# Two transformer layers with linear and rotary attention and mixtures of experts: projecting a core's own queries and the value bias on the tensor engine, and reordering masks, norms and a last signal around it

## The chip, the cores and the metric

The kernel runs on the eight cores of one Trainium2 chip, one program for all, each core with its own inputs. Four sequences of 512 tokens go in; two cores share a sequence. Both compute layer 0 for the whole sequence, and in layer 1 each core finishes two of the four tiles of 128 tokens. The cores exchange nothing. The metric is the device time of the slowest core, in microseconds (us), as a median of runs.

Engines: PE is the tensor engine, DVE the vector engine, ACT the scalar engine, POOL the GpSimd engine, SP the queue that issues DMAs.

## What is computed

The reference, in short form (the helpers of the two attentions, and the experts in one line):

```python
x = x + _L0_attn_ref(_layernorm(x), ...)
x = x + _L0_ffn_ref(_layernorm(x), ...)
x = x + _L1_attn_ref(_layernorm(x), ...)
x = x + _L1_ffn_ref(_layernorm(x), ...)

def _L0_attn_ref(x, Wq, Wk, Wkg1, Wkg2, bkg2, Wv, Wg, bg, Wo):   # 8 heads, chunks of 128
    gkc = cumsum(gk);  qd = q * exp(gkc);  kd = k * exp(gkc[-1] - gkc)
    A = qd @ (k * exp(-gkc)).T
    o_intra = where(mask, A, 0.0) @ v            # within a chunk
    o_inter = qd @ S;  S = exp(gkc[-1]) * S + kd.T @ v   # state over chunks
    return (silu(g) * headnorm(o_intra + o_inter)) @ Wo
def _L1_attn_ref(x, rms_w, wq, bq, wk, bk, wv, bv, wo, bo):      # 16 heads of 16, causal
    xn = rms_norm(x, rms_w)
    q, k = apply_rope(xn @ wq + bq), apply_rope(xn @ wk + bk)
    v = xn @ wv + bv
    return softmax(causal(q @ k.T / 4)) @ v @ wo + bo + x
# experts: silu(x @ Wg) * (x @ Wu), weighted by a router, @ Wd; 8 experts in layer 0, 16 of 176 and a shared one in layer 1
```

## The kernel before

fp32 products are made of three passes in a rounded format (`mm3`, L69): a matrix is split into a high part, rounded by ACT or POOL, and a low part, the difference, by DVE or POOL; then high x high, high x low and low x high are summed. Every engine's program is written out by hand in order, and semaphores join them; nothing schedules. So an instruction stands exactly where the function of its engine has it, and what waits holds up all behind it on that engine. `keep_clock` (L76) issues matmuls whose result nobody reads ("fillers"), to keep PE busy through a wait.

The work goes through four stages. (1) `linear_attention` (L175): norm, projections, gates and decays, then per tile n of four the scores of eight heads (`scores(n)`, PE), their mask (`masked(n)`, DVE, a predicated copy from two PSUM banks that alternate with n, so scores(n) waits for mask n-2), the values (two calls of `values`), the turned keys (`ends_turned`), products kd x v for the state, `outputs(n)`, and after tiles 0 and 1 `variances(0)` of the squares that ACT makes (L307). ACT's order there is: silu of the gate, two roundings of expert chunks, `kd`, `v_sb` (waits for `v_psum`, the end of the second call of `values`), a table load, six roundings of expert chunks, the Square of outputs 0 and 1, then Ln and Exp of the variances. (2) `experts` (L594) with 16 chunks of 128 hidden columns: for each chunk PE makes gate and up products (`up`) four chunks ahead and the down product (`down`) into four PSUM tiles; weights stream through a ring of 8 slots, ACT rounding and POOL making the low part (`WeightStream.low`, L160), for which PE waits chunk by chunk. POOL works in this order (L1689 to L1699): low parts 0 to 5, a wait for the routing weights (`wx`), 6 and 7, then `split_rotary_weights` (the second attention's w, sel, wo; L1597 on), then 8 to 15. The expert result is added to x in two halves by DVE (`added`, L785), both behind the last down product. (3) `rotary_attention` (L1026): moments and norm in two halves f (transposes `transposed(f)` wait for `xr`), keys projected for both halves, queries for all 512 tokens of which a mask in the rotation table leaves the core's own 256, values with their bias added by DVE. Then per t of four (four heads each) keys and queries are stacked by a selection matmul (`keys_stacked`, `queries_stacked`), evicted by ACT (`k_stack`) and by ACT and DVE half each (`q_stack`, two heads each, except t=1, all on ACT), scores with a running maximum on DVE (`maxima`), and the weighted sum. (4) `experts` again on the two own tiles, a norm slot by slot (`moments`, `roots`, `normalised`), 25 chunks, one add at the end.

The lines of the change: masks at L430 to L442, PE's order at L564 to L577; `roots` and its calls L706 to L735; `added` L785 and `down` L810; fillers L843 and L1381; projections L1386 to L1402; `angled` L1247; `q_stacked` L1135 and L1267; the evictions of the values L1325; PE's order ahead of the first scores L1498 to L1517; the weights' load and split L1578.

## Time and profile before

| | |
|---|---|
| median of three runs | 253.49 us (252.67 to 253.5) |
| the profiled execution, its own time | 252.16 us |
| span of its slowest core, 1 | 250.0 us |
| spans of all cores | 247.7 to 250.0 us |
| PE busy | 230.7 us, 92% |
| PE loading weights | 185.0 us, 74% |
| DVE busy | 160.8 us, 64% |
| ACT busy | 126.5 us, 51% |
| POOL busy | 117.6 us, 47% |
| chain that ended last | PE 71%, DVE 16%, ACT 5% |

A timeline row has the start in us, the time in us, the engine, the line of the kernel, the operation, what it writes and reads, shapes and how many instructions it merges; behind it, in brackets, how long the engine was idle ahead of it and what ended the wait. Matmul times are modelled from start to end of one and overlap. A window row has the stretch and its length, then the busy time and count of PE, PEld, DVE, ACT and POOL, the granted clock of PE as a share of 2.4 GHz, the share of the DMA engines and GB/s.

### The profile page before, as it was taken

To read this page: it belongs to the slowest core of one execution; us is meant where nothing else is said; L and a number is where in the kernel's file an instruction comes from. 1 tells how busy PE (TensorE), PEld (TensorE's weight loads), DVE (VectorE), ACT (ScalarE), POOL (GpSimd) and SP (SyncE) were. 2 spreads that over 40 slices of the span, in tenths; PEclk is the share of its full clock that TensorE was granted. 3 is DMA by queue.
4 is the path that set the end of the run, shared out by engine and by line. 5 is a ranking of instruction groups with operands and counts; after the bars stand their busy time and mean duration, and the time that the engine had idled before them with its cause. 6 is when DMAs were issued, how large, how long until landed. Compare 5 with 4: busy or idle time off the path is not lost.

```text
span 250.0 us, 4614 instructions; the slowest of 8 cores (247.7 to 250.0 us)
## 1 busy us (share of the span) xinstructions
PE 230.7 (92%) x1650; PEld 185.0 (74%) x1650; DVE 160.8 (64%) x439; ACT 126.5 (51%) x251; POOL 117.6 (47%) x137
## 2 busy tenths in 40 slices
PE   7798998699999999999899999998978989999994
PEld 2587865487788888898579445564746989999983
DVE  2779777749673635356778778883385976555572
ACT  2579863243444444425351347757624547666341
POOL 7319860200997353549400358405331259998200
PEclk9799999799999999999999999999999999999998
DMA  5889000880023242427600000000029704660001
GB/s 144 265 275 305 30 3 0 272 243 3 0 63 126 67 126 66 127 63 185 195 0 0 0 3 1 0 4 1 3 67 260 242 1 125 185 191 9 3 0 42
DMA packets 10166, 23.07 MB, mean 92 GB/s; under 512 B 2080, under 2 KB 3616, under 8 KB 10016
## 3 DMA queue, kind: packets, MB, share of 16 engines
q1 hardware_dynamic: 10144, 22.79, 30.6%
q8 instruction: 13, 0.21, 0.3%
q14 instruction: 9, 0.07, 0.1%
HBM read 22.52 MB, written 0.26 MB: 91 GB/s over the span
## 4 chain that ended last, share of the span: by engine, by line
PE 71%; DVE 16%; ACT 5%; issue 3%; DMA 2%; POOL 1%; SPq 1%; DVEq 0%; ACTq 0%
PE psum L71 17%; PE psum L73 16%; PE psum L72 16%; PE psum L80 4%; PE psum L1433 3%; DMA con<-in_con 2%; PE psum L1471 2%; PE psum L1457 2%; DVE psum L1282 2%; PE psum L527 2%; DVE x_h_lo L768 1%; PE psum L1460 1%; DVE psum L778 1%; ACT a_q_stack L1140 1%; DVE x_xhat L715 1%
## 5 line engine op out<-in xcount | busy, mean ns | idle before, releaser
L164 POOL TENSOR_TENSOR ring_lo<-ring_raw,ring_hi 128x128 fp32r<-128x128 f32 (+2 forms) x96 | 83.1, 899 | 61.5 <-ACT ring_hi L158 27.8
L71 PE MATMUL psum<-x_xT_hi,ring_hi 128*128 128x256 f32 (+1 forms) x166 | 54.6, 329 | 0.8 <-POOL ring_lo L164 0.7
L72 PE MATMUL psum<-x_xT_lo,ring_hi 128*128 128x256 f32 (+1 forms) x166 | 53.8, 324 | 0.0
L73 PE MATMUL psum<-x_xT_hi,ring_lo 128*128 128x256 f32 (+1 forms) x166 | 53.8, 324 | 0.0
L744 DVE TENSOR_TENSOR x_gat<-psum,x_sil 128x256 f32<-128x256 f32 (+1 forms) x41 | 21.6, 528 | 36.2 <-PE psum L73 35.2
L664 ACT ACTIVATE x_sil<-psum 128x256 f32<-128x256 f32 (+1 forms) x41 | 19.0, 469 | 37.7 <-PE psum L73 37.7
L158 ACT ACTIVATE ring_hi<-ring_raw 128x768 fp32r<-128x768 f32 x41 | 33.9, 846 | 6.4 <-DMA ring_raw<-in_f 6.4
L71 PEld LDWEIGHTS psum<-x_xT_hi,ring_hi 128*128 128x128 f32 x166 | 31.5, 190 | 3.6 <-POOL ring_lo L164 0.9
L73 PEld LDWEIGHTS psum<-x_xT_hi,ring_lo 128*128 128x128 f32 x166 | 31.5, 190 | 2.8
L71 PE MATMUL psum<-ring_hi,x_h_hi 128*128 128x256 f32 x114 | 32.5, 285 | 0.8 <-DVE x_h_lo L768 0.7
L72 PEld LDWEIGHTS psum<-x_xT_lo,ring_hi 128*128 128x128 f32 x166 | 31.5, 190 | 2.2
L72 PE MATMUL psum<-ring_lo,x_h_hi 128*128 128x256 f32 x114 | 31.9, 280 | 0.0
L73 PE MATMUL psum<-ring_hi,x_h_lo 128*128 128x256 f32 x114 | 31.8, 279 | 0.0
L778 DVE TENSOR_TENSOR psum<-psum,x_gat 128x256 f32<-128x256 f32 (+1 forms) x38 | 20.5, 540 | 4.8 <-PE psum L871 2.9
L685 ACT ACTIVATE x_h_hi<-psum 128x256 fp32r<-128x256 f32 (+1 forms) x38 | 18.0, 474 | 10.2 <-DVE psum L778 10.2
L71 PEld LDWEIGHTS psum<-ring_hi,x_h_hi 128*128 128x128 f32 x114 | 21.4, 188 | 2.2 <-DVE x_h_lo L768 1.4
L72 PEld LDWEIGHTS psum<-ring_lo,x_h_hi 128*128 128x128 f32 x114 | 21.4, 188 | 0.5
L768 DVE TENSOR_TENSOR x_h_lo<-psum,x_h_hi 128x256 fp32r<-128x256 f32 (+1 forms) x38 | 20.1, 529 | 2.4 <-ACT x_h_hi L685 2.0
L73 PEld LDWEIGHTS psum<-ring_hi,x_h_lo 128*128 128x128 f32 x114 | 21.4, 188 | 0.0
L80 PE MATMUL psum<-conb 128*128 128x512 bf16 x80 | 20.2, 379 | 0.8 <-DVE x L790 0.8
L1282 DVE CUSTOM_DVE_ANT_0 psum<-psum,conb 128x512 f32<-128x512 f32 (+1 forms) x32 | 17.3, 579 | 2.3 <-PE psum L1433 2.3
L1152 ACT ACTIVATE a_prob<-psum 128x512 f32<-128x512 f32 x24 | 14.3, 599 | 8.0 <-PE psum L1460 7.8
(308 smaller groups left out, 404.9 us busy)
## 6 DMA issues: line engine op xcount, KB each, us to landing
ring_raw<-in_f SPq DMA_DIRECT2D x41, 384.0 KB, 4.0
l_rope<-in_rope SPq DMA_DIRECT2D x1, 1092.5 KB, 9.8
l_w_raw<-in_w SPq DMA_DIRECT2D x1, 768.0 KB, 4.3
con<-in_con SPq DMA_DIRECT2D x1, 528.5 KB, 8.1
x<-in_x SPq DMA_DIRECT2D x2, 256.0 KB, 3.4
a_w_raw<-in_w SPq DMA_DIRECT2D x1, 512.0 KB, 7.7
l_sel_raw<-in_stack SPq DMA_DIRECT2D x1, 512.0 KB, 5.9
l_wo_raw<-in_wo SPq DMA_DIRECT2D x1, 512.0 KB, 7.4
```

Of the source, the lines that this page charges most:

```text
L71: pe.matmul(out, w_hi, x_hi, start=first, stop=False, skip_group_check=True)
L72: pe.matmul(out, w_hi, x_lo, start=False, stop=False, skip_group_check=True)
L73: return pe.matmul(out, w_lo, x_hi, start=False, stop=last, skip_group_check=True)
L80: pe.matmul(unread, left, right, start=True, stop=True, skip_group_check=True)
L158: act.activation(self.of(c).hi[:, :], self.of(c).raw[:, :], ACT.Copy).then_inc(self.s["high"], 1)
L164: last = pool.tensor_tensor(self.of(c).lo[:, part], self.of(c).raw[:, part], self.of(c).hi[:, part].bitcast(f32), ALU.subtract)
L664: act.activation(sil[c % DEEP][:, :], gate_at(c), ACT.Silu).then_inc(s["silu"], 1)
L685: act.activation(h_hi[c % HB][:, :], h_of(c), ACT.Copy).then_inc(s["h_hi"], 1)
L744: dve.tensor_tensor(gat[c % NG][:, :], up_at(c), sil[c % DEEP][:, :], ALU.mult).then_inc(s["gated"], 1)
L768: dve.tensor_tensor(h_lo[c % HB][:, :], h_of(c), h_hi[c % HB][:, :].bitcast(f32), ALU.subtract).then_inc(s["h_lo"], 1)
L778: dve.tensor_tensor(h_of(c), weights, gat[c % NG][:, :], ALU.mult).then_inc(s["scaled"], 1)
L1282: last = dve.tensor_tensor_reduce(score, score, later, 1.0, -BIG, ALU.add, ALU.max, mx[:, slot, h:h + 1])
```

## The change

In the first attention the mask of tile 3 stands right behind the other three on DVE, and PE makes scores 1 and 2 ahead of the turned keys and of the second half of the values, and scores 3 ahead of kd x v. In the second norm of `experts` with two tiles (the last norm) both slots share one Newton step of the root; the fillers at the start of both `experts` follow one list, which gives the first expert stage four more. `down` signals half of the last chunk, and the first of two adds waits for that alone. In the second attention the norm has fewer fillers. The query weights are given twice, at column 0 for cores that own tiles 0 and 3, at 256 for those of 1 and 2, with zeros in the place of the other: each core adds both products over 256 columns (tiles picked with a step), so w has 1024 columns instead of 768, and the rotation table 512 fewer. The value bias is a product of ones and the bias (high and low part) into PSUM ahead of the values; ACT evicts them. Values 0 and 1 stand ahead of the stacked keys, 2 behind the stacked queries, 3 behind the second scores. Stacked queries of t=0 are made twice, so ACT and DVE read different banks at once; DVE scales its heads in one instruction.

```diff
-W1QA, W1KA, W1V, W1N = 0, 256, 512, 768
+W1Q, W1KA, W1V, W1N = (0, 256), 512, 768, 1024
...
-        masked(0)
-        masked(1)
-        masked(2)
+        for n in range(NT):
+            masked(n)
...
-        masked(3)
...
+        scores(1)
+        scores(2)
         ends_turned()
         values(range(CH, NT)).then_inc(s["v_psum"], 1)
-        scores(1)
-        scores(2)
+        scores(3)
         pe.wait_ge(s["kd"], 1)
         pe.wait_ge(s["v_sb"], 1)
         for n in range(NT - 1):
             last = pe.matmul(bank(7)[:, n * D:(n + 1) * D] if n < 2 else bank(6)[:, 0:D], kd[:, n, :], v_sb[:, n, :],
                              start=True, stop=True, skip_group_check=True)
         last.then_inc(s["kv_psum"], 1)
-        scores(3)
...
-        def roots(f):
-            of_half = tiles_of(f)
+        def roots(f, of_half):
...
         moments(0)
         if by_half:
-            roots(0)
+            roots(0, tiles_of(0))
             add_second(dve, 1)
             moments(1)
+            normalised(0)
+            roots(1, tiles_of(1))
         else:
             add_second(dve, 1)
-            roots(0)
-        normalised(0)
-        if not by_half:
             moments(1)
-        roots(1)
+            roots(1, slice(0, tiles))
+            normalised(0)
         normalised(1)
...
-        dve.wait_ge(stream.s["used"], first_chunk + chunks)
+        if part < parts - 1:
+            dve.wait_ge(s["half"], 1)
+        else:
+            dve.wait_ge(stream.s["used"], first_chunk + chunks)
...
+                if c == chunks - 1 and t == HT - 1:
+                    last.then_inc(s["half"], 1)
...
-        for f in range(2):
-            for step in ("stats", "var_eps", "rstd0"):
-                pe.wait_ge(s[step], f + 1)
-                if f == 0 or not by_half:
-                    keep_clock(pe, bank(5), *spare)
-            if f == 1 and by_half:
-                keep_clock(pe, bank(5), *spare, 1)
-            transposed(f)
+        steps = [(step, f, 2) for f in range(2) for step in ("stats", "var_eps", "rstd0")]
+        for step, f, times in steps[:5]:
+            pe.wait_ge(s[step], f + 1)
+            keep_clock(pe, bank(5), *spare, times)
+        transposed(0)
+        pe.wait_ge(s["rstd0"], 2)
+        keep_clock(pe, bank(5), *spare, 1)
+        transposed(1)
...
         def q_stacked(t):
             act.wait_ge(s["qs_psum"], t + 1)
-            if t == 0:
-                act.wait_ge(s["qs_dve"], 1)
             for hh in range(on_act(t)):
-                last = act.activation(q_stack[t % 3][:, hh, :], q_bank(t)[:, 0:TQ], ACT.Copy, scale=head(hh))
+                last = act.activation(q_stack[t % 3][:, hh, :], (bank(3) if t == 0 else q_bank(t))[:, 0:TQ], ACT.Copy, scale=head(hh))
             last.then_inc(s["qs_act"], 1)
...
+        def values(m):
+            act.wait_ge(s["v_psum"], m + 1)
+            act.activation(vs[:, 2 * m:2 * m + 2, :, 0:DH1], v_bank(m).rearrange("p (i h v) -> p i h v", i=2, h=H1), ACT.Copy).then_inc(s["v_sb"], 1)
+
+        act.wait_ge(ready["pad"], 1)
         k_stacked(0)
         q_stacked(0)
+        values(0)
         k_stacked(1)
+        values(1)
         q_stacked(1)
...
-        step(dve.tensor_tensor(qa[:, :], qa[:, :], qb[:, :], ALU.add))
-        by_slot = qa[:, :].rearrange("p (s j t) -> p s j t", s=NS, j=per_slot)
-        dve.tensor_tensor(qrot[:, :].rearrange("p (s t) -> p s t", s=NS), by_slot[:, :, 0, :], by_slot[:, :, 1, :], ALU.add).then_inc(s["q_rot"], 1)
+        dve.tensor_tensor(qrot[:, :], qa[:, :], qb[:, :], ALU.add).then_inc(s["q_rot"], 1)
...
-            for hh in range(on_act(t), HPT):
-                last = dve.tensor_scalar(q_stack[t % 3][:, hh, :], q_bank(t)[:, 0:TQ], head(hh), None, ALU.mult)
-            last.then_inc(s["qs_dve"], 1)
+            heads = HPT - on_act(t)
+            dve.tensor_tensor(q_stack[t % 3][:, on_act(t):, :], q_bank(t)[:, 0:TQ].unsqueeze(1).broadcast_to([P, heads, TQ]),
+                              rope[:, R_HEAD + on_act(t):R_HEAD + HPT].unsqueeze(2).broadcast_to([P, heads, TQ]), ALU.mult).then_inc(s["qs_dve"], 1)
...
-            for step, times in (("stats", 3), ("var_eps", 5), ("rstd0", 4)):
+            for step, times in (("stats", 3), ("var_eps", 4), ("rstd0", 3 - 2 * f)):
...
-        project(bank(4), W1QA, of(0))
         pe.wait_ge(s["xT_lo"], 2)
         for m in range(2):
             project(bank(2 + m), W1KA + m * P, of(1)).then_inc(s["k_psum"], 1)
-        project(bank(4), W1QA, of(1)).then_inc(s["q_psum"], 1)
-        project(bank(5), W1QA + P, slice(0, T)).then_inc(s["q_psum"], 1)
-        for i in range(NT):
+
+        own_hi, own_lo = ([xT[:, k, :].rearrange("p (i t) -> p i t", t=P) for k in range(KC)] for xT in (xT_hi, xT_lo))
+        for m in range(2):
+            for o, tiles in enumerate(TILE_STEP):
+                for k in range(KC):
+                    col = W1Q[o] + m * P
+                    last = mm3(pe, bank(4 + m)[:, 0:TQ], w.hi[:, k, col:col + P], w.lo[:, k, col:col + P], own_hi[k][:, tiles, :], own_lo[k][:, tiles, :],
+                               (o, k) == (0, 0), (o, k) == (len(OWN) - 1, KC - 1))
+            last.then_inc(s["q_psum"], 1)
+
+        def values(i):
+            out, tt = v_bank(i // 2)[:, (i % 2) * D:(i % 2 + 1) * D], slice(i * P, (i + 1) * P)
+            pe.matmul(out, ones[:, :], bv_hi[:, :], start=True, stop=False, skip_group_check=True)
+            pe.matmul(out, ones[:, :], bv_lo[:, :], start=False, stop=False, skip_group_check=True)
             for k in range(KC):
-                tt = slice(i * P, (i + 1) * P)
-                last = mm3(pe, v_bank(i // 2)[:, (i % 2) * D:(i % 2 + 1) * D], xT_hi[:, k, tt], xT_lo[:, k, tt],
-                           w.hi[:, k, W1V:W1V + D], w.lo[:, k, W1V:W1V + D], k == 0, k == KC - 1)
+                last = mm3(pe, out, xT_hi[:, k, tt], xT_lo[:, k, tt], w.hi[:, k, W1V:W1V + D], w.lo[:, k, W1V:W1V + D], False, k == KC - 1)
...
+            if t == 0:
+                stacked(t, 0, qrot_hi, qrot_lo, TQ, bank(3))
...
+        pe.wait_ge(ready["bv"], 1)
+        values(0)
+        values(1)
         pe.wait_ge(ready["sel"], 1)
         pe.wait_ge(s["rot_lo"], 1)
-        keep_clock(pe, bank(3), *spare, 4)
+        keys_stacked(0)
+        keep_clock(pe, bank(2), *spare, 1)
         pe.wait_ge(s["rot_lo"], 2)
-        keys_stacked(0)
         queries_stacked(0)
-        keep_clock(pe, bank(3), *spare, 3)
-        pe.wait_ge(s["ks"], 1)
-        keep_clock(pe, bank(3), *spare, 3)
-        pe.wait_ge(s["qs_dve"], 1)
-        keep_clock(pe, bank(3), *spare, 2)
+        values(2)
         for m in range(NU):
             scores(0, m)
-            if m >= 1:
+            if m == 1:
+                values(3)
+                keys_stacked(1)
+            elif m >= 2:
                 keep_clock(pe, bank(4), *spare, 2)
-            if m == 1:
-                keys_stacked(1)
             if m == 3:
                 queries_stacked(1)
...
+        pool.wait_ge(s["small"], 48)
+        pool.tensor_copy(ones[:, :], con[0:1, C_TRI:C_TRI + P])
+        pool.tensor_copy(bv_hi[:, :], rows[0:1, 0:D]).then_inc(s["bv_hi"], 1)
+        pool.wait_ge(s["bv_hi"], 1)
+        pool.tensor_tensor(bv_lo[:, :], rows[0:1, 0:D], bv_hi[:, :].bitcast(f32), ALU.subtract).then_inc(s["bv"], 1)
...
+    queries = np.concatenate([even(q), odd(q)], 1)
+    w1 = [by_rows(np.concatenate([queries if own == tiles else np.zeros_like(queries) for own in OWN] + [even(k), odd(k), a["L1_attn_wv"]], 1))
+          for tiles in OWN]
...
```

Where instructions moved, engine by engine, as the two programs have them. PE in the first attention, from the scores of tile 0 to the outputs (L527, in the changed file L525, are scores, L512/L510 the turned keys, L574/L573 kd x v). Before:

```order
L527 MATMUL psum<-a_qd,a_kn 128x128 x8
...
L512 MATMUL psum<-con,a_kdT 128x128 x4
...
L527 MATMUL psum<-a_qd,a_kn 128x128 x16
L574 MATMUL psum<-a_v_sb,a_kd 128x256 x3
L527 MATMUL psum<-a_qd,a_kn 128x128 x8
L543 MATMUL psum<-a_at,a_v_sb 32x128 x8
```

And now:

```order
L525 MATMUL psum<-a_qd,a_kn 128x128 x8
...
L525 MATMUL psum<-a_qd,a_kn 128x128 x16
L510 MATMUL psum<-con,a_kdT 128x128 x4
...
L525 MATMUL psum<-a_qd,a_kn 128x128 x8
L573 MATMUL psum<-a_v_sb,a_kd 128x256 x3
L541 MATMUL psum<-a_at,a_v_sb 32x128 x8
```

The two left-out stretches are twelve matmuls of values each; the second now has two groups of scores more ahead of it. POOL in the first expert stage, from the low parts of chunks 5, 6 and 7 to those of 8 to 15:

```order
 L164 TENSOR_TENSOR ring_lo<-ring_raw,ring_hi 128x768 x3
-L115 CAST l_w_hi<-l_w_raw 128x1536
-L117 TENSOR_TENSOR l_w_lo<-l_w_raw,l_w_hi 128x1536
-L1600 CAST l_sel<-l_sel_raw 128x2048
+L115 CAST l_w_hi<-l_w_raw 128x2048
+L117 TENSOR_TENSOR l_w_lo<-l_w_raw,l_w_hi 128x2048
+L1610 CAST l_sel<-l_sel_raw 128x2048
 L115 CAST l_wo_hi<-l_wo_raw 128x1024
 L117 TENSOR_TENSOR l_wo_lo<-l_wo_raw,l_wo_hi 128x1024
+L1614 CAST l_ones<-con 1x128
+L1615 CAST l_bv_hi<-l_rows 1x256
+L1617 TENSOR_TENSOR l_bv_lo<-l_rows,l_bv_hi 1x256
```

The second attention's w is a third larger, and three instructions on one partition came behind its wo, ahead of chunk 8. PE in the second attention, behind the projections, up to the second scores (L1409 and L1410, now L1416 and L1417, stack keys or queries, L1433, now L1442, are scores, L80 fillers, L1405 and L1406 the bias). Before:

```order
L80 MATMUL psum<-conb 128x512 x4
L1409 MATMUL psum<-a_krot_hi,l_sel 128x512
L1410 MATMUL psum<-a_krot_lo,l_sel 128x512
L1409 MATMUL psum<-a_qrot_hi,l_sel 128x256
L1410 MATMUL psum<-a_qrot_lo,l_sel 128x256
L80 MATMUL psum<-conb 128x512 x8
L1433 MATMUL psum<-a_k_stack,a_q_stack 128x512 x2
L80 MATMUL psum<-conb 128x512 x2
L1409 MATMUL psum<-a_krot_hi,l_sel 128x512
```

And now, without the values' own matmuls:

```order
L1416 MATMUL psum<-a_krot_hi,l_sel 128x512
L1417 MATMUL psum<-a_krot_lo,l_sel 128x512
L80 MATMUL psum<-conb 128x512
L1416 MATMUL psum<-a_qrot_hi,l_sel 128x256
L1417 MATMUL psum<-a_qrot_lo,l_sel 128x256
...
L1405 MATMUL psum<-l_bv_hi,l_ones 128x256
...
L1442 MATMUL psum<-a_k_stack,a_q_stack 128x512 x2
L1405 MATMUL psum<-l_bv_hi,l_ones 128x256
...
L1416 MATMUL psum<-a_krot_hi,l_sel 128x512
```

Eleven of twelve fillers ahead of the first scores are gone, and values of tiles 2 and 3 stand in their place and between the scores.

## Rows read from the trace of the kernel before

**Rows 1.** The page, busy tenths of PE in 40 slices of 6.25 us
```profile
PE   7798998699999999999899999998978989999994
```
**Rows 2.** Span and granted clock by core: core 4
```profile
core 4: 248.6 us, clock 0.992
```
**Rows 3.** Windows, 47.4 to 50.5 us: core 1, then core 4 (clock behind POOL)
```profile
47.40:50.50 3.10, 3.10 (x16) 2.40 (x16) 1.46 (x4) 0.60 (x1) 1.44 (x1) 0.50 1.08 335
...
47.40:50.50 3.10, 2.83 (x24) 2.38 (x22) 1.64 (x4) 1.16 (x2) 1.64 (x1) 1.00 0.97 250
```
**Rows 4.** Timeline of PE, core 1: start, us, operation [idle before, releaser]
```profile
45.76 0.66 PE L825 MATMUL psum<-con,x_xhat 128*128 128x128 f32 x4 [1.86 <-DVE x_xhat L715]
```
**Rows 5.** Timeline of ACT in the first attention
```profile
25.62 1.02 ACT L301 ACTIVATE a_v_sb<-psum 128x1024 f32<-128x1024 f32 x1 [0.82 <-PE psum L73]
...
27.96 4.52 ACT L158 ACTIVATE ring_hi<-ring_raw 128x768 fp32r<-128x768 f32 x6
32.38 0.58 ACT L307 ACTIVATE a_sq<-psum 128x512 f32<-128x512 f32 x1
```
**Rows 6.** Timeline of PE there: turned keys, scores 1 and 2, variances
```profile
23.56 0.60 PE L512 MATMUL psum<-con,a_kdT 128*128 128x128 f32 x4
...
25.51 2.06 PE L527 MATMUL psum<-a_qd,a_kn 64*128 64x128 f32 x32
...
33.09 1.13 PE L550 MATMUL psum<-a_sq,con 128*128 128x256 f32 x4
```
**Rows 7.** Timeline of DVE there: the first mask
```profile
23.34 1.35 DVE L413 COPY_PREDICATED a_at<-con,psum 128x1024 f32<-128x1024 uint32 x1
```
**Rows 8.** Timeline of POOL in the first expert stage
```profile
62.10 3.64 POOL L164 TENSOR_TENSOR ring_lo<-ring_raw,ring_hi 128x768 fp32r<-128x768 f32 x2 [13.27 <-DVE x_wx L762]
65.68 1.47 POOL L115 CAST l_w_hi<-l_w_raw 128x1536 fp32r<-128x1536 f32 x1
67.23 3.52 POOL L117 TENSOR_TENSOR l_w_lo<-l_w_raw,l_w_hi 128x1536 fp32r<-128x1536 f32 x1
...
73.65 2.41 POOL L117 TENSOR_TENSOR l_wo_lo<-l_wo_raw,l_wo_hi 128x1024 fp32r<-128x1024 f32 x1
76.02 1.86 POOL L164 TENSOR_TENSOR ring_lo<-ring_raw,ring_hi 128x768 fp32r<-128x768 f32 x1
```
**Rows 9.** Timeline of PE there: the first matmul of expert chunk 8
```profile
78.36 0.39 PE L71 MATMUL psum<-x_xT_hi,ring_hi 128*128 128x512 f32 x1
```
**Rows 10.** Timeline of PE in the second attention, up to scores of t=1
```profile
124.94 3.19 PE L80 MATMUL psum<-conb 128*128 128x512 bf16 x14
127.96 0.60 PE L1371 MATMUL psum<-con,a_xr 128*128 128x128 f32 x4
...
130.24 0.28 PE L71 MATMUL psum<-a_xT_hi,l_w_hi 128*128 128x256 f32 x1
...
130.94 0.28 PE L71 MATMUL psum<-a_xT_hi,l_w_hi 128*128 128x256 f32 x1
...
141.11 0.73 PE L1433 MATMUL psum<-a_k_stack,a_q_stack 128*128 128x512 f32 x2
...
146.01 0.80 PE L1433 MATMUL psum<-a_k_stack,a_q_stack 128*128 128x512 f32 x2 [0.30 <-ACT a_q_stack L1140]
```
**Rows 11.** Timeline of DVE there: first add, second xr, second xT_lo
```profile
120.36 0.69 DVE L790 TENSOR_TENSOR x<-x,psum 128x512 f32<-128x512 f32 x1 [1.83 <-PE psum L73]
...
126.57 0.73 DVE L1222 TENSOR_SCALAR a_xr<-x,a_mv,a_roots 128x256 f32<-128x256 f32 x2
...
129.47 0.88 DVE L1228 SCALAR_TENSOR_TENSOR a_xT_lo<-psum,l_cols,a_xT_hi 128x256 fp32r<-128x256 f32 x2 [0.73 <-ACT a_xT_hi L1122]
```
**Rows 12.** Timeline of ACT there: the first stacked queries
```profile
140.22 0.84 ACT L1140 ACTIVATE a_q_stack<-psum,l_rope 128x256 fp32r<-128x256 f32 x2 [0.52 <-DVE a_q_stack L1272]
```
**Rows 13.** Timeline of DVE in the last norm: second add, second statistics
```profile
184.55 0.42 DVE L1364 TENSOR_TENSOR xo<-xo,psum 128x256 f32<-128x256 f32 x1
...
186.00 0.42 DVE L697 BATCH_NORM_STATS2 x_st<-xo 128x6 f32<-128x256 f32 x1
```

More of the change, by code:

```diff
@@ L1030, in sb @@
         return ctx.enter_context(nc.sbuf_tensor(f"a1_{name}", shape, dt))
-    w, wo, sel, rope, cols, rows, vs, mparts, ready = weights
+    w, wo, sel, rope, cols, rows, (ones, bv_hi, bv_lo), vs, mparts, ready = weights
     st, mv = sb("st", [P, NT, 6]), sb("mv", [P, NT, 2])
@@ L1325, in vector @@
         q_stacked(0)
-        dve.wait_ge(ready["pad"], 1)
-        for m in range(2):
-            dve.wait_ge(s["v_psum"], m + 1)
-            for i in range(2):
-                last = dve.tensor_tensor(vs[:, 2 * m + i, :, 0:DH1], v_bank(m)[:, i * D:(i + 1) * D].rearrange("p (h v) -> p h v", h=H1),
-                                         rows[:, 0:D].rearrange("p (h v) -> p h v", h=H1), ALU.add)
-        last.then_inc(s["v_sb"], 1)
         for m in range(NU):
@@ L1451, in keys @@
             if t == 0 and u == 2:
-                pe.wait_ge(s["v_sb"], 1)
+                pe.wait_ge(s["v_sb"], 2)
             if NU * t + u >= KEY_BANKS:
@@ L1575, in rotary_attention, with load_rotary @@
     return {"gpsimd": gpsimd, "scalar": scalar, "vector": vector, "tensor": tensor, "added": added}
-def load_rotary(nc, outer, between, temporary, kept, dram):
-    s = sems(nc, kept, "l1", "small w_in w_hi w wo_in wo_hi wo sel_in sel pad")
+def load_rotary(nc, outer, between, temporary, kept, con, dram):
+    s = sems(nc, kept, "l1", "small w_in w_hi w wo_in wo_hi wo sel_in sel pad bv_hi bv")
     w, wo = Pair(nc, outer, "l1_w", [P, KC, W1N]), Pair(nc, outer, "l1_wo", [P, NST, D])
@@ L1607, in pads @@
         pool.memset(vs[:, :, :, DH1:DH1 + 1], 1.0).then_inc(s["pad"], 1)
-    return (w, wo, sel, rope, cols, rows, vs, mparts, s), sync, gpsimd, pads
+    return (w, wo, sel, rope, cols, rows, (ones, bv_hi, bv_lo), vs, mparts, s), sync, gpsimd, pads
 def build(nc, dram, out):
@@ L1860 @@
     for core in range(NCORES):
-        own = dict(host, **of_core[core % shares])
+        own = dict(host, **of_core[core % shares], w1=w1[core % shares])
         own["x"] = a["L0_attn_x"][core // shares]
```

29 lines of the change are left out of this document (15 added, 14 removed).

## The prediction

> **What bounds the kernel now.** I first read spans and clocks by core, since the slowest core is the time: core 1 ends at 250.0 us (cores 0 and 5 look like it), core 4, the slowest of the other five, at 248.6 [rows 2]. The profiled execution took 252.16 us for a span of 250.0; the median of the three runs, 253.49, lies 1.33 above it. I work on the profiled execution and add the difference to the median. The windows then show what sets core 1 apart: from 47.4 to 50.5 us its TensorE was granted 0.50 of 2.4 GHz, i.e. 1.2 GHz, while core 4, at the same place in the program, kept 1.00 [rows 3]. Ahead of it PE had idled 1.86 us [rows 4].
>
> The chain of waits says PE for 71% of the span. That is true of the two expert stages (47 to 118 and 189 to 247 us), where PE has hardly a gap (its slices read 9 from 50 to 110 us [rows 1]). In between, the chain alternates between engines, and a share of busy time tells nothing; there I read each engine's timeline for the instruction that ends a wait last. The reader should see three such places: ACT's row ahead of the Square in the first attention [rows 5], POOL's row ahead of expert chunk 8 [rows 8, 9], and PE's row of matmuls and evictions up to the first scores of the second attention [rows 10 to 12].
>
> **First attention.** Two groups of scores (8 matmuls each) move ahead of the turned keys and the second half of the values. On PE nothing is added. But ACT waits for those values: its eviction of v_sb at 25.62 waited for PE 0.82 us, and behind it stand, without any gap, a table load, six roundings of chunks (4.52) and the Square at 32.38 [rows 5]. Two groups of scores take 2.06 us, of which 0.07 overlaps what follows [rows 6]: 1.99. The second group now also waits for the first mask, which ends at 23.34+1.35 = 24.69 [rows 7], while PE is there at 23.56+1.00 = 24.56: 0.15 to 0.2 with the signal. So v_psum and all of ACT's row come 2.15 later. The Square is what the variance matmuls wait for: they start at 33.09, 0.13 after it ends [rows 5, 6]; from there lv, rs, y and the projection follow one another. The mask of tile 3, the thing moved forward on DVE, was done in time before (outputs(3) came behind the variances on PE). Cost: **+2.1**. Ends: 0 if something else absorbs it (I see no idle time of ACT between v_sb and Square that could), +2.3.
>
> **Query weights on POOL.** w1 grows from 1536 to 2048 columns. POOL rounds and splits it in the middle of a row without gaps that begins when the routing weights are ready (62.10) and ends with the low part of chunk 8 at 76.02+1.86 = 77.88 [rows 8]. PE takes that chunk up at 78.36 [rows 9]: 0.48 of slack, some 0.45 after the signal. The cast takes 1.47 for 1536 columns, so at most 0.49 more; the subtraction 2.41 for 1024 and 3.52 for 1536, so 1.11 more [rows 8]. The three new instructions on one partition (casts of 128 and 256 elements, a subtraction of 256) have no row. Lower end 0, if one partition costs nothing; upper end as with 128 partitions: 0.12+0.25+0.59 by proportion plus 0.1 each for start and signal, 1.3. I take 1.0, nearer to the upper, since the rows that are nearest in elements are full-width. In sum 2.6, minus 0.45: PE stands still for **+2.15** (1.15 to 2.45). PE is full before and behind [rows 1], so nothing gives it back.
> The Trainium skill (GPSIMD Engine Reference, "Elementwise — side-by-side cycle accounting") gives 4497 ns for a two-input operation of 2048 fp32 elements; from 3.52 that is 0.98 more instead of 1.11, and the stall 2.02 instead of 2.15. The same page's dispatch section says that each core works on its own 16 partitions of every instruction, by which the three small ones cost their upper end and the stall is 2.45.
>
> **Half signal and fewer filler matmuls.** The first add of the expert result (120.36) waited for all 12 last matmuls [rows 11]; half of them are now enough, 6 x 0.117 = 0.70 earlier (0.117: 130.24 to 130.94 is six matmuls [rows 10]). DVE's chain to the second xr, which ended at 126.57+0.73 = 127.30 [rows 11], then ends at 126.60. PE's transposes came at 127.96, behind 14 fillers (3.19) [rows 10]; with 10 left, 0.9 less, and two gone ahead of the first transposes too, PE is there first and waits for xr: 126.66, **-1.30**. (The second add still waits for everything, but is wanted only behind the first moments.)
>
> **Own queries.** 24 matmuls of 256 columns replace 12 of 256 and 6 of 512: the same columns. But the first 6 stood ahead of the second half of the keys (130.24 to 130.94 [rows 10]); without them that half starts when its xT_lo is ready. That ended at 129.47+0.88 = 130.35 [rows 11] and moves by the same -1.30 as the transposes, so with the signal PE starts at 129.10: -1.84. From 130.50 PE is the bound: 24 x 0.117 = 2.81, values 0 and 1 with their bias 16 x 0.117 = 1.87, keys stacked 0.57, a filler 0.25, four matmuls of stacked queries 0.57 and drain 0.10: 136.67. DVE is ready by then: its products shrink to 256 columns and two adds to one, so its query low part ends near 135.4. Then ACT's two evictions (0.84, which before came after DVE's two, 140.22 [rows 12]) and the signal: first scores at 137.57 against 141.11 [rows 10], -3.54. The eight bias matmuls contract one row only; no row of the trace shows such a one. Ends: nothing, or twice a full one; I take the 0.117 of the full ones with their 256 columns. Six of them lie on the path, so that is 0.7 either way.
> From the first scores to those of t=1 it was 4.90 (141.11 to 146.01). Now values(3), 8 x 0.117 = 0.94, stands in there, minus two fillers with their switch 0.45: +0.45. At 146.01 the gain is **-3.1**, the -1.30 contained. values(2), the values' evictions, now on ACT, and the four adds of DVE that they replace lie beside that. Ends, with the bias matmuls: -2.4 and -3.8. DVE's query stacking of t=2 and 3, one instruction instead of two, is hidden by PE's own work there: 0.
>
> **Last norm.** The second slot's statistics started at 186.00, behind the first slot's root and xhat, though its add was done at 184.97 [rows 13]. Now they start at once, 0.99 earlier, but both xhat come behind one root, and PE has a filler and the first transposes ahead of the second: 0.33+0.25. **-0.4** (0 to -0.7). The chain of routing behind it starts earlier by as much. The half signal does not touch the last stage, which adds in one part.
>
> **Clock at 47 us.** Four more fillers stand in the idle stretch of [rows 4]; transposes wait for xhat anyway, so they cost 0. If they hold the clock up, core 1 saves half of 3.10 less the 0.27 that core 4 idles there: **-1.3** on cores 0, 1 and 5 alone [rows 3], which then are level with core 4 (250.0-1.3 = 248.7, against 248.6).
>
> **Sum.** Every core: +2.1 +2.15 -3.1 -0.4 = +0.75. Slowest core: -1.3 +0.75 = -0.55. That makes 251.6 for an execution like the profiled one and **253.0** for the median, 0.2% less. A measurement of this kernel can tell about 0.5%, 1.27 us, from no change.
>
> **Rivals.**
> (1) One of the two losses isn't there: the values come early enough for ACT, or POOL's new work fits its slack. For it: the slack is only inferred from one order of events, and the one-partition operations may be nearly free. Against: both waits stand in the trace on every number they need, and the w1 part alone exceeds the slack by 1.15. It gives -0.55-2.1 = -2.65: 250.8.
> (2) The clock falls at the new gap. PE would stand still 2.15 us at 78 us, longer than the 1.86 after which core 1 fell and core 4 did not [rows 3, 4]. If one of eight cores falls to 1.2 GHz for about the 3.1 us seen here, in a stage where PE is full, it loses 1.55: +1.0, 254.5, and with the upper end of POOL's work +1.3, 254.8: slower than before. It decides from a stall as long as that earlier gap on; against it speaks that PE is full on both sides of this one, and was not there. The Trainium skill (TensorE: Matmul & The Clock Gate, "HAM oscillation — how this bites in real kernels") ties such a fall to the wait between bursts of matmuls.
> (3) The fillers do not hold the clock at 47 us: +0.75 instead of -0.55, 254.2, no change to the measurement.
>
> **How the numbers follow.** My case 0.58, rival (1) 0.2, (2) 0.14, (3) 0.08. In my case the ends of the terms leave some 1.3 to either side, so a fifth of it is faster by over 1.27 and a twentieth slower. Faster: 0.12+0.19 = 0.31. Slower: 0.03, half of (2), 0.07, and 0.02 of (3): 0.12. Same: 0.57. The range reaches down to rival (1) and up to (2): 250.6 to 254.8.
>
> **What would show it.** In the changed kernel: ACT's v_sb near 27.8 and the Square near 34.5; a wait of PE of about 2 us for ring_lo at chunk 8, with POOL's low part ending near 80.5 (on that core's own clock); the distance from the first add of x to the first scores down from 20.75 to about 17.9; in the last norm the statistics of slot 1 right behind its add; clock 1.00 behind 47 us on all cores. I am wrong if the Square does not move, if PE does not wait at chunk 8, or if the second attention's gain is eaten before t=0.

## The result and the profile after

The changed kernel takes 255.87 us (median) against 253.5 of the kernel before on the same chip: the ratio is **1.010** (95% interval 1.0063 to 1.0136), slower by 1.0%, some 2.5 us. One of its four executions, at 271.96, ran in a slow state in which the cores of one die were granted 0.81 to 0.85 of the clock; the ratio leaves it out. I had forecast 0.2% faster, at 253.0, and gave "slower" 0.12.

In the profiled execution (255.03 us, span 252.8) core 7 is the slowest. Its page, PE and its clock in 40 slices of 6.3 us, and from the costliest groups the row of PE's first matmul of a product (busy, mean ns of one, idle time ahead of it and what ended it):

```profile
PE   7598987799996999999899998998987989999994
...
PEclk9999999999999799999999999999999999999999
...
L71 PE MATMUL psum<-x_xT_hi,ring_hi 128*128 128x256 f32 (+1 forms) x166 | 55.1, 332 | 3.0 <-POOL ring_lo L164 3.0
```

PE's row, full from 50 to 110 us before [rows 1], has a hole (the digit 6) in the slice from 76 us. Its clock shows a 7 in the next slice. The hole has a name: POOL's `ring_lo`. The spans by core:

```profile
core 4: 251.3 us, clock 0.993
...
core 7: 252.8 us, clock 0.993
```

and the windows from 82 to 85 us, core 4 and then core 7 (the granted clock stands behind POOL's busy time):

```profile
82.00:85.00 3.00, 3.00 (x14) 2.46 (x15) 0.03 (x1) 1.44 (x3) 1.61 (x1) 1.00 0.13 53
...
82.00:85.00 3.00, 3.00 (x9) 2.34 (x9) 0.00 (x0) 0.77 (x2) 1.49 (x1) 0.56 0.04 12
```

The fall to 1.2 GHz that cores 0, 1 and 5 had at 47 us [rows 3] is gone on all eight. Cores 1, 5 and 7 fall behind the new wait instead. What such a fall costs can be read: from the first matmul of chunk 8 to the second transposes of the second attention it is 48.64 to 48.67 us on the five cores that kept the clock and 50.09 to 50.23 on the three that did not, **1.5 us**.

For the rest I use core 4, the only one whose clock fell at the same places in both executions. Its start, which the change does not touch, was 0.22 shorter in the second one; the first line of the table sets that apart. The starts, in us:

| instruction (line before, after) | before | after | delay so far | change of it | forecast |
|---|---|---|---|---|---|
| scores of tile 0 (L527, L525) | 21.14 | 20.92 | -0.22 | -0.22 | 0 |
| variances, first attention (L550, L548) | 33.29 | 35.36 | 2.07 | +2.29 | +2.1 |
| last down product, first expert stage (L71) | 117.61 | 122.19 | 4.58 | +2.51 | +2.15 |
| second transposes, second attention (L1371, L1370) | 126.98 | 130.50 | 3.52 | -1.06 | -1.30 |
| first scores (L1433, L1442) | 140.11 | 142.59 | 2.48 | -1.04 | -2.24 |
| second scores | 145.00 | 148.26 | 3.26 | +0.78 | +0.45 |
| last experts, first matmul | 189.01 | 191.69 | 2.68 | -0.58 | -0.4 |
| end | 248.6 | 251.3 | 2.7 | 0 | 0 |

Counted from the scores of tile 0, the variances come at 14.43 to 14.44 on all eight cores, against 12.14 to 12.15 before.

Both losses are there, each a little above its forecast. Of the gain that should have paid for them more than half is missing: 1.32 instead of 3.09 from the last down product to the second scores. The rows behind it, first ACT in the first attention, which answer to [rows 5]:

```profile
27.98 1.02 ACT L301 ACTIVATE a_v_sb<-psum 128x1024 f32<-128x1024 f32 x1 [0.83 <-PE psum L73]
...
30.31 4.51 ACT L158 ACTIVATE ring_hi<-ring_raw 128x768 fp32r<-128x768 f32 x6
34.73 0.57 ACT L307 ACTIVATE a_sq<-psum 128x512 f32<-128x512 f32 x1
```

and PE there, from the outputs of tile 1 to the variances, which stood without a wait before [rows 6]:

```profile
33.80 0.64 PE L541 MATMUL psum<-a_at,a_v_sb 128*32 128x128 f32 x16
35.36 1.13 PE L548 MATMUL psum<-a_sq,con 128*128 128x256 f32 x4 [0.92 <-ACT a_sq L307]
```

POOL in the first expert stage [rows 8], and PE around its first matmul of chunk 8 [rows 9]:

```profile
66.77 1.90 POOL L115 CAST l_w_hi<-l_w_raw 128x2048 fp32r<-128x2048 f32 x1
68.75 4.63 POOL L117 TENSOR_TENSOR l_w_lo<-l_w_raw,l_w_hi 128x2048 fp32r<-128x2048 f32 x1
...
78.63 0.28 POOL L1614 CAST l_ones<-con 1x128 fp32r<-1x128 f32 x1
78.86 0.39 POOL L1615 CAST l_bv_hi<-l_rows 1x256 fp32r<-1x256 f32 x1
79.33 0.71 POOL L1617 TENSOR_TENSOR l_bv_lo<-l_rows,l_bv_hi 1x256 fp32r<-1x256 f32 x1
80.02 3.59 POOL L164 TENSOR_TENSOR ring_lo<-ring_raw,ring_hi 128x768 fp32r<-128x768 f32 x2
```
```profile
79.33 0.27 PE L73 MATMUL psum<-ring_hi,x_h_lo 128*128 128x256 f32 x1
81.86 0.50 PE L71 MATMUL psum<-x_xT_hi,ring_hi 128*128 128x512 f32 x1 [2.25 <-POOL ring_lo L164]
82.20 0.40 PE L72 MATMUL psum<-x_xT_lo,ring_hi 128*128 128x512 f32 x1
```

The wait is 2.23 to 2.27 on all eight cores. It is counted from the end of the matmul ahead of it. The two starts are 2.53 apart, where before they were 0.11 apart (77.27 and 77.38 on core 4), and the next start comes after 0.34 instead of 0.23. Together that is 2.53 lost, in the table 2.51. The subtraction of 2048 columns takes 4.63, the 1.11 more of my sum; the three instructions on one partition take 1.39 from the first's start to the next chunk's.

PE in the second attention, which answers to [rows 10]: the fillers, the second transposes, then the first tile of values with its two bias matmuls (its fourth and fifth full matmul left out) and the first of the second tile, and the scores:

```profile
127.94 2.32 PE L80 MATMUL psum<-conb 128*128 128x512 bf16 x10
130.50 0.66 PE L1370 MATMUL psum<-con,a_xr 128*128 128x128 f32 x4 [0.24 <-DVE a_xr L1230]
...
137.48 0.38 PE L1405 MATMUL psum<-l_bv_hi,l_ones 1*128 1x256 f32 x1
137.71 0.28 PE L1406 MATMUL psum<-l_bv_lo,l_ones 1*128 1x256 f32 x1
137.91 0.39 PE L71 MATMUL psum<-l_w_hi,a_xT_hi 128*128 128x256 f32 x1
138.14 0.28 PE L72 MATMUL psum<-l_w_lo,a_xT_hi 128*128 128x256 f32 x1
138.25 0.28 PE L73 MATMUL psum<-l_w_hi,a_xT_lo 128*128 128x256 f32 x1
...
138.62 0.28 PE L73 MATMUL psum<-l_w_hi,a_xT_lo 128*128 128x256 f32 x1
138.82 0.38 PE L1405 MATMUL psum<-l_bv_hi,l_ones 1*128 1x256 f32 x1
...
142.59 0.63 PE L1442 MATMUL psum<-a_k_stack,a_q_stack 128*128 128x512 f32 x2
...
148.26 0.80 PE L1442 MATMUL psum<-a_k_stack,a_q_stack 128*128 128x512 f32 x2 [0.29 <-ACT a_q_stack L1141]
```

Matmuls are pipelined, so their price is the distance of two starts. It is 0.117 between full ones (those that contract 128 rows), but 0.23, 0.20 and 0.23 behind the two bias matmuls and the first full one, and 0.20 from the last full one to the next bias matmul. A tile's eight matmuls take 1.34 instead of 0.94.

### The profile page after: what moved, and what is told of

Read it like the earlier page. It is cut to its first block, busy times and chain, and to the rows that moved or that the text cites. A ratio compares the mean times of both kernels' runs of the same rounds, so it can differ in the third digit from the quotient of the medians.

```text
span 252.8 us, 4606 instructions; the slowest of 8 cores (251.3 to 252.8 us)
## 1 busy us (share of the span) xinstructions
PE 230.2 (91%) x1650; PEld 184.0 (73%) x1650; DVE 158.7 (63%) x428; ACT 127.0 (50%) x253; POOL 120.3 (48%) x140
## 4 chain that ended last, share of the span: by engine, by line
PE 55%; DVE 21%; POOL 8%; ACT 8%; issue 4%; DMA 3%; SPq 1%; DVEq 0%; ACTq 0%
PE psum L71 14%; PE psum L73 12%; PE psum L72 12%; POOL ring_lo L164 3%; DMA con<-in_con 3%; PE psum L1442 2%; PE psum L1480 2%; ACT ring_hi L158 2%; PE psum L1466 2%; DVE psum L1288 2%; POOL l_w_lo L117 2%; PE psum L525 1%; PE psum L80 1%; DVE x_gat L741 1%; DVE x_h_lo L765 1%
## 5 line engine op out<-in xcount | busy, mean ns | idle before, releaser
L71 PE MATMUL psum<-x_xT_hi,ring_hi 128*128 128x256 f32 (+1 forms) x166 | 55.1, 332 | 3.0 <-POOL ring_lo L164 3.0
L71 PEld LDWEIGHTS psum<-x_xT_hi,ring_hi 128*128 128x128 f32 x166 | 31.6, 190 | 6.0 <-POOL ring_lo L164 3.4
L71 PE MATMUL psum<-ring_hi,x_h_hi 128*128 128x256 f32 x114 | 32.5, 285 | 0.8 <-DVE x_h_lo L765 0.7
L683 ACT ACTIVATE x_h_hi<-psum 128x256 fp32r<-128x256 f32 (+1 forms) x38 | 17.9, 472 | 10.3 <-DVE psum L775 10.3
L71 PEld LDWEIGHTS psum<-ring_hi,x_h_hi 128*128 128x128 f32 x114 | 21.4, 188 | 2.2 <-DVE x_h_lo L765 1.4
L80 PE MATMUL psum<-conb 128*128 128x512 bf16 x64 | 16.7, 379 | 0.8 <-DVE x_st L695 0.7
```

Source lines behind the costliest of these rows:

```text
L71: pe.matmul(out, w_hi, x_hi, start=first, stop=False, skip_group_check=True)
L80: pe.matmul(unread, left, right, start=True, stop=True, skip_group_check=True)
L683: act.activation(h_hi[c % HB][:, :], h_of(c), ACT.Copy).then_inc(s["h_hi"], 1)
```

## The experiments

Twelve kernels, each timed against the kernel before in five rounds (the four one-row matmuls in a row in three); ratios are to the kernel before. My theory by then: +2.0 from the first attention and +2.25 from POOL add up in the end; the wait at chunk 8 brings the clock down; and bias matmuls of one row ate the second attention's gain. Rivals are named in each expectation.

**First attention put back.** PE's and DVE's order as before:

```diff
-        scores(1)
-        scores(2)
         ends_turned()
         values(range(CH, NT)).then_inc(s["v_psum"], 1)
-        scores(3)
+        scores(1)
+        scores(2)
```

with scores(3) back behind the kd x v products and masked(3) behind the states.

> The changed kernel with the first attention's order on PE and DVE put back. If moving two groups of scores ahead of the second half of the values costs what I said, the eviction of v_sb, the Square and the variance matmuls come 2.0 to 2.2 us earlier on every core, PE's wait at chunk 8 stays 2.25, and the time is 2.0 below the changed kernel: ratio to the kernel before 1.002 (changed: 1.010). If the first attention is hidden by something later (rival), the variances move and the end does not: 1.010.

Ratio 1.0038 (1.0021 to 1.0055). Counted from the scores of tile 0, the variances come at 12.14 to 12.16 on all cores, as in the kernel before and 2.29 ahead of the changed one. The wait at chunk 8 stays 2.23 to 2.27. The gain by the ratios is 1.6 us, under the 2.0 expected, but the two intervals leave room for 2.3. In the profiled execution four cores fall behind chunk 8 instead of three, and the three slowest of them had fallen at the start too; in that of the changed kernel no core fell at both places. The first attention's cost reaches the end.

**POOL takes chunks 8 and 9 earlier.**

```diff
         pool.tensor_copy(sel[:, :], sel_raw[:, :]).then_inc(s["sel"], 1)
+        low(RING)
         pool.wait_ge(s["wo_in"], 16)
         wo.split(pool, s["wo_hi"], 1, s["wo"])
+        low(RING + 1)
         pool.wait_ge(s["small"], 48)
...
-                split_rotary_weights(pool)
-                for c in range(RING, CH0):
+                split_rotary_weights(pool, lambda c: stream.low(pool, c))
+                for c in range(RING + 2, CH0):
```

> The changed kernel with POOL's low parts of chunks 8 and 9 moved ahead, behind the selection's cast and behind wo; nothing is left out. If the wait of 2.25 us at chunk 8 is POOL's row alone, it is gone (under 0.3), and if the fall of the clock behind it on cores 1, 5 and 7 is due to that wait, no core falls to 1.2 GHz between 75 and 90 us: 2.25 on each core and some 0.6 more on the slowest, ratio 0.998 to 1.000. If the fall has another cause, it stays on some cores and only 2.25 is gained: 1.001. If ACT's high part of chunk 8 is the real bound, the wait stays and the ratio is 1.010.

Ratio 0.9975 (0.9959 to 0.9991): 3.2 us below the changed kernel, slightly more than expected. POOL's low part of chunk 8 on core 4, and PE's first matmul of it, now without a wait:

```profile
75.72 1.84 POOL L164 TENSOR_TENSOR ring_lo<-ring_raw,ring_hi 128x768 fp32r<-128x768 f32 x1 [0.26 <-ACT ring_hi L158]
```
```profile
79.69 0.39 PE L71 MATMUL psum<-x_xT_hi,ring_hi 128*128 128x512 f32 x1
```

No core falls there. From the variances to the stage's last L71 it is what it was before, 85.47 on core 4 (85.48 before, 88.00 in the changed kernel), so POOL's row had cost all of the 2.5. The wait of 0.26 for ACT shows that POOL could not take the chunk any earlier.

**Both.**

> Both edits together. If the two costs add up (my theory), 2.0 + 2.25 + 0.6 = 4.9 below the changed kernel: ratio 0.990 to 0.992, faster than the kernel before by what the second attention and the last norm give. If one hides the other, 0.998.

Ratio 0.9882 (0.9857 to 0.9908), 5.5 us below the changed kernel: the two costs add up. It is more than the 4.9 expected; with the sizes of the trace the sum is 2.3 + 2.5 + 0.6 = 5.4.

**The bias with 128 rows.** The identity in the place of one row of ones, and the bias on all partitions:

```diff
-    ones, bv_hi, bv_lo = (outer.enter_context(nc.sbuf_tensor(f"l1_{k}", [1, m], f32r)) for k, m in (("ones", P), ("bv_hi", D), ("bv_lo", D)))
+    ones, bv_hi, bv_lo = (outer.enter_context(nc.sbuf_tensor(f"l1_{k}", [P, m], f32r)) for k, m in (("ones", P), ("bv_hi", D), ("bv_lo", D)))
...
-        pool.tensor_copy(ones[:, :], con[0:1, C_TRI:C_TRI + P])
-        pool.tensor_copy(bv_hi[:, :], rows[0:1, 0:D])
+        pool.tensor_copy(ones[:, :], con[:, C_ID:C_ID + P])
+        pool.tensor_copy(bv_hi[:, :], rows[:, 0:D])
```

and bv_lo likewise.

> The changed kernel with the value bias multiplied by a 128x128 identity, all 128 rows of it, in the place of a single row of ones: the same number of matmuls, instructions and columns. If matmuls that contract one row are what made the values of a tile 1.34 us long where eight full ones would be 0.94, PE's values shrink by 0.3 to 0.4 for each tile, and the second scores come 0.9 to 1.2 earlier: ratio 1.005 to 1.006. If a price of the two additional instructions in themselves, whatever their rows, is behind it (rival), the values stay at 1.34 and the ratio at 1.010.

Ratio 1.0057 (1.0035 to 1.008). PE on core 1, the same place as above:

```profile
137.47 0.28 PE L1405 MATMUL psum<-l_bv_hi,l_ones 128*128 128x256 f32 x1
137.59 0.28 PE L1406 MATMUL psum<-l_bv_lo,l_ones 128*128 128x256 f32 x1
137.70 0.28 PE L71 MATMUL psum<-l_w_hi,a_xT_hi 128*128 128x256 f32 x1
...
138.42 0.28 PE L1405 MATMUL psum<-l_bv_hi,l_ones 128*128 128x256 f32 x1
```

The distances are 0.12, and a tile takes 0.95. From the second transposes to the second scores core 4 now takes 16.45, against 17.76 in the changed kernel and 18.02 before: the edit of the queries, values and evictions is worth 1.57 us, where I forecast 1.79 and the changed kernel showed 0.26. POOL's three instructions take about as long on 128 partitions (0.29, 0.40 and 0.72, against 0.28, 0.39 and 0.71 on one): the wait at chunk 8 is 2.26 to 2.29.

**Four one-row matmuls in a row.** Is it each such matmul, or the change from 128 rows to one and back?

```diff
+        bias(0)
+        bias(1)
         values(0)
         values(1)
```

where values() of tiles 0 and 1 no longer issues its own pair, and tile 1's first bias matmul goes without the start flag.

> The changed kernel with the one-row bias matmuls of tiles 0 and 1 issued as four in a row, ahead of both tiles' values; same matmuls otherwise. Now each of a pair and each of the two matmuls at its edges starts 0.09 to 0.11 late, 0.40 for a tile. If it is the change between one row and 128 rows that costs, about 0.2 to 0.3 of the 2.59 from the first bias matmul to the stacked keys is saved; if every one-row matmul takes about 0.2 of itself (rival), at most 0.2 is. The end moves by under 0.3: ratio 1.009 to 1.010 either way, so it is read in the trace.

PE on core 4, the four and the first two behind them:

```profile
138.13 0.38 PE L1405 MATMUL psum<-l_bv_hi,l_ones 1*128 1x256 f32 x1
138.36 0.28 PE L1406 MATMUL psum<-l_bv_lo,l_ones 1*128 1x256 f32 x1
138.47 0.28 PE L1405 MATMUL psum<-l_bv_hi,l_ones 1*128 1x256 f32 x1
138.60 0.27 PE L1406 MATMUL psum<-l_bv_lo,l_ones 1*128 1x256 f32 x1
138.80 0.39 PE L71 MATMUL psum<-l_w_hi,a_xT_hi 128*128 128x256 f32 x1
139.02 0.28 PE L72 MATMUL psum<-l_w_lo,a_xT_hi 128*128 128x256 f32 x1
```

From the first bias matmul to the stacked keys it is 2.21 instead of 2.59. The starts within the four are 0.11 and 0.13 apart, like those of full ones. The excess stands at the two changes, in sum 0.40 whether two or four stand between them. So it is the change of rows that costs, all of it: 0.38 is saved, more than I expected. The ratio, 1.0099 (1.0067 to 1.0132), is too coarse to show 0.4 us.

**Fillers in the wait at chunk 8.** Nine filler matmuls into the bank that the product writes next. For that the wait for the low part goes behind the wait for the bank:

```diff
-            pe.wait_ge(stream.s["low"], first_chunk + c + 1)
...
+            if first_chunk + c == RING and name == "gate_psum":
+                keep_clock(pe, out, *spare, 9)
+            pe.wait_ge(stream.s["low"], first_chunk + c + 1)
```

> The changed kernel, POOL's row untouched, with nine filler matmuls of 512 columns (9 x 0.227 = 2.04 us) on PE where it waits 2.25 us for the low part of chunk 8. If it is PE's standing still that lets the clock fall there, no core falls to 1.2 GHz between 75 and 90 us though chunk 8 is as late as before: the slowest core gains about 0.6 to 1.0, the others nothing, ratio 1.006 to 1.008. If the fall comes from something else there (rival: the load of the transfers or of POOL), three of eight cores fall as before and the ratio stays 1.010.

PE on core 4 (one of the nine is missing in the trace):

```profile
79.89 1.89 PE L80 MATMUL psum<-conb 128*128 128x512 bf16 x8
82.08 0.50 PE L71 MATMUL psum<-x_xT_hi,ring_hi 128*128 128x512 f32 x1 [0.30 <-POOL ring_lo L164]
```

Ratio 1.0079 (1.0056 to 1.0102). Chunk 8 is as late as in the changed kernel (46.51 behind the variances, against 46.50), POOL's row is the same, and no core falls, where 18 of 40 did in the five kernels with the unfilled wait. So it is PE's standing still that lets the clock fall.

**The four fillers at 47 us alone, on the kernel before.**

```diff
-        for f in range(2):
-            for step in ("stats", "var_eps", "rstd0"):
-                pe.wait_ge(s[step], f + 1)
-                if f == 0 or not by_half:
-                    keep_clock(pe, bank(5), *spare)
-            if f == 1 and by_half:
-                keep_clock(pe, bank(5), *spare, 1)
-            transposed(f)
+        steps = [(step, f, 2) for f in range(2) for step in ("stats", "var_eps", "rstd0")]
+        for step, f, times in steps[:5]:
+            pe.wait_ge(s[step], f + 1)
+            keep_clock(pe, bank(5), *spare, times)
+        transposed(0)
+        pe.wait_ge(s["rstd0"], 2)
+        keep_clock(pe, bank(5), *spare, 1)
+        transposed(1)
```

The same list serves the last norm. There it leaves one filler between the two slots' transposes, where six stood.

> The kernel before with only the four more filler matmuls ahead of the first expert norm's transposes. If they hold the clock, no core falls to 1.2 GHz at 47 us, where cores 0, 1 and 5 fell before: the slowest core ends at 248.5 to 248.8 instead of 250.0, ratio 0.994 to 0.996. If the fall at 47 us is chance, unmoved by fillers, 1.000.

Ratio 0.9951 (0.9935 to 0.9968), slowest core 248.9 instead of 250.0, no fall at 47 us. From the second scores to the last experts' first matmul it stays 43.97 to 43.99. The four fillers on core 4:

```profile
43.35 1.09 PE L80 MATMUL psum<-conb 128*128 128x512 bf16 x4 [0.72 <-DVE x_st L697]
```

**Half signal and fewer fillers alone, on the kernel before.** The signal after half of the last chunk's matmuls, and the fewer fillers in the second attention's norm.

> The kernel before with only the signal after half of the last chunk's matmuls and the fewer fillers in the second attention's norm. My prediction says 1.30 us for the second transposes of that norm, the changed kernel showed about 1.06 (126.98 to 130.50 on core 4 against 4.58 of delay at the last expert chunk): ratio 0.995 to 0.996. Behind them, the first 6 query matmuls still stand ahead of the keys. If PE's fillers were not what bounded it (rival), 1.000.

Ratio 0.9953 (0.9932 to 0.9973). From the first add to the second transposes core 4 takes 7.22, against 7.60 before and 7.23 in the changed kernel; with the 0.69 by which that add itself comes earlier, 1.06 to 1.07 us are gained.

**One root step alone, on the kernel before.** DVE's part of the last norm, without PE's:

```diff
-            roots(0)
-        normalised(0)
-        if not by_half:
             moments(1)
-        roots(1)
+            roots(1, slice(0, tiles))
+            normalised(0)
```

> The kernel before with only the last norm's one root step. My prediction says 0.4 us earlier (0 to 0.7), the changed kernel showed 0.57 on core 4: ratio 0.997 to 0.999. If both slots' xhat behind one root delay PE's first transposes more than the second gains (rival), 1.000 to 1.002.

Ratio 1.0026 (1.0006 to 1.0046), slower, where I had expected faster. From the second scores to the last experts' first matmul it is 44.52 instead of 43.99. PE on core 4 shows why:

```profile
188.10 0.44 PE L824 MATMUL psum<-con,x_xhat 128*128 128x128 f32 x2 [1.57 <-DVE x_xhat L714]
188.38 1.46 PE L80 MATMUL psum<-conb 128*128 128x512 bf16 x6
189.67 0.38 PE L824 MATMUL psum<-con,x_xhat 128*128 128x128 f32 x2
```

Six fillers stand between the two slots' transposes. While the second slot had its own root behind the first, they filled a wait; now its xhat is ready, and they are the wait.

**Root step and filler places together, on the kernel before.** The one root step and the list of fillers of the experiment at 47 us, in one kernel.

> The kernel before with the last norm's one root step and the new places of PE's fillers, at 47 us and in the last norm. With the root step alone the way from the second scores to the last experts' first chunk was 44.52 instead of 43.99 (0.53 longer), with the fillers alone 43.99, in the changed kernel 43.44. If six fillers between the two slots' transposes are what made the root step alone slower, it is 43.44 here, 0.55 below the kernel before, and the clock stays up at 47 us: ratio 0.992 to 0.994. If the 43.44 came from the second attention's other edits (rival), 44.0 or more and 0.995 to 0.997.

Ratio 0.9928 (0.9902 to 0.9954), and the same way is 43.42 to 43.46 on all cores, as in the changed kernel, where PE shows one filler there:

```profile
189.62 0.44 PE L827 MATMUL psum<-con,x_xhat 128*128 128x128 f32 x2 [0.71 <-DVE x_xhat L712]
189.89 0.38 PE L80 MATMUL psum<-conb 128*128 128x512 bf16 x1
190.11 0.38 PE L827 MATMUL psum<-con,x_xhat 128*128 128x128 f32 x2
```

**Three of ACT's roundings moved.** The changed order of the first attention, with `high` of chunks 5, 6 and 7 at the end of ACT's part:

```diff
-        for c in range(EARLY, RING):
+        for c in range(EARLY, RING - 3):
             stream.high(act, c)
...
         high(1)
+        for c in range(RING - 3, RING):
+            stream.high(act, c)
```

> The changed kernel with its order on PE and DVE, and only three of ACT's six roundings (3 x 0.75 = 2.26 us) moved from ahead of the first Square to behind the last work of the first attention. If the late values cost 2 us because ACT's row stands between them and the Square, the Square comes some 1.4 us earlier, at 33.2 on core 4 (PE's outputs end about there and bound it then), the variances with it, and the ratio is 1.004 to 1.006. If PE's own later outputs were the cause (rival), the variances stay at 35.4 and the ratio at 1.010.

Ratio 1.0087 (1.0059 to 1.0116), where I had expected 1.004 to 1.006. ACT's Square and PE's outputs and variances on core 4:

```profile
33.53 0.60 ACT L307 ACTIVATE a_sq<-psum 128x512 f32<-128x512 f32 x1 [0.67 <-PE psum L543]
```
```profile
34.04 0.65 PE L543 MATMUL psum<-a_at,a_v_sb 128*32 128x128 f32 x16
34.61 1.13 PE L550 MATMUL psum<-a_sq,con 128*128 128x256 f32 x4
```

The scores of tile 0 start at 21.16 here and at 20.92 in the changed kernel. Counted from them, on every core, the Square is 1.43 earlier (12.38 instead of 13.81), as expected, but the variances only 0.98 (13.46 instead of 14.44). They now start without a wait right behind PE's outputs, and those hang on the late values too, by way of v_sb, the kd x v products and DVE's kv and states (PE waits 0.69 for the first of them). ACT's row carries 0.98 of the 2.29. The other 1.31 is on a second way that I had not named.

**The three repairs together:** old first attention, early chunks 8 and 9, bias with 128 rows.

> The changed kernel with three repairs: the first attention in its old order, POOL's low parts of chunks 8 and 9 early, the bias by full-row matmuls. If the parts add up: 0.988 of the first two together, less 1.2 us for the third: 0.983 to 0.985. If the third is hidden once the others are gone, 0.988.

248.17 us, ratio 0.9823 (0.9796 to 0.985): faster than both kernels, 1.8% below the one before, and slightly better than expected.

## Why the prediction was wrong

The slowest core was to gain 0.55 and lost 2.77 (250.04 to 252.81). Of the 3.3 us between, 2.1 are terms of the sum, 1.5 of them own queries, values and bias. Another 1.7 are the clock: it was to give 1.3 back, but core 1 had lost only 1.2 at 47 us, and core 7 now loses 1.6 at chunk 8. Start and end, which the change does not touch, were 0.5 shorter on core 7. One of the signs that I had named came half true: the gain of the second attention is eaten before t=0. From the first add to the first scores core 4 takes 19.32, against 20.73 before and the 17.9 of the forecast.

- **First attention, +2.1:** measured +2.29. The mechanism was half of it: ACT's row ahead of the Square did bound the variances, but PE's own way, 1.31 later than before, ended only 0.98 ahead of it. I called ACT's the only one because its rows stood without a gap.
- **POOL, +2.15:** the wait is 2.25, and by the starts of the matmuls the stage is 2.51 longer. The mechanism is right. What was too small is the term of the three instructions on one partition: 1.0 in the sum, 1.39 measured. The Trainium skill's rule (GPSIMD Engine Reference, "Instruction dispatch"), that each core works on its own 16 partitions, put them at their upper end, 1.3; the trace agrees: 1.39 us, and about as long with 128 partitions. The Trainium skill's figure for a two-input operation of 2048 elements (same page, "Elementwise — side-by-side cycle accounting"), 4497 ns, is 0.13 under the 4.63 measured; the measurement decides.
- **Half signal, -1.30:** measured -1.06, and as much by itself. The first add comes 0.69 earlier, as forecast, but DVE's chain from it to the second xr is 0.23 longer: one TENSOR_SCALAR behind the first moments takes 0.42 instead of 0.17. Why, stays open.
- **Own queries, values and bias:** this is the step that failed. "I take the 0.117 of the full ones" priced a matmul by its columns. It holds for the matmul and not for the change of rows ahead of and behind it: 0.40 a tile. With 128 rows the same stretch gains 1.57 of the forecast 1.79; as it stands 0.26. My bounds (nothing to twice a full one) allowed +0.7. (In the sum, 0.94 less 0.45 is 0.49 and not 0.45, which changes nothing.) The measured shortfall is 1.5, and 1.3 of it goes with the 128 rows. It falls on all four tiles, of which I had put three on the path: values(2), put beside ACT's evictions, now ends at the scores' start. The own queries and the evictions were run only together, so the remaining 0.2 is not assigned. The Trainium skill (TensorEngine Tiling (Array Packing), "Key Properties") says that changing the tiling mode drains the engine. The trace agrees if one-row matmuls run in another mode than full ones, which no row shows; it was the rule to weigh, and I did not.
- **Last norm, -0.4:** measured -0.58 (0.55 in the experiment on the kernel before), but only together with the moved fillers, to which I had given no share.
- **Clock at 47 us, -1.3:** the mechanism is right; no fall on 88 cores of the eleven kernels that have the fillers, 10 on 24 cores of the three that have not. The fall had cost cores 0, 1 and 5 1.0 to 1.2, read from the variances to the stage's last L71.
- **Rival (2)** had the mechanism and its price, 1.5 us, and I gave it 0.14, with one core in eight falling. The gap of 1.86 us had brought down three of eight; a longer one should have been taken to do no less. It was the base case: with it my own sum would have read 254.5, above the kernel before, and still 1.4 under the 255.87 measured. Against it I held that PE is full on both sides. It was, and three of eight cores fell all the same.

## What to carry to other kernels

A wait of the matmul engine in a full stage costs its length and, on some cores, the clock behind it; with eight cores the slowest counts, so a gap like one that already brought a core down is to be priced as if it will again. Ahead of adding work to the helper engine, place it by deadlines: the same POOL work behind the next chunk's low part cost nothing. Matmuls of one row between full ones are priced at the change, so put them together or give them all 128 rows. And fillers are work as soon as what they waited for comes early.

## What the hardware showed unexpectedly

- Which cores fall differs from one profiled execution to the next, though the wait is the same on all: behind 2.23 to 2.29 us without a matmul, 18 of 40 cores fell (five kernels); with the wait filled or gone, none of 32 (four kernels). What picks the core stays open.
- Matmuls of one row cost 0.11 to 0.13 us for 256 columns, like those of 128 rows; a change to them and back costs 0.40 us.
- POOL's instructions on one partition cost what full-width ones do: casts of 128 and 256 elements take 0.28 and 0.39, a subtraction of 256 takes 0.71; on 128 partitions they take 0.29, 0.40 and 0.72.
